# Three batches of probability-value products per kv head instead of seven

## The chip, the cores and the metric

The kernel runs on the 8 cores of one Trainium2 chip, one launch, and no core talks to another. The time is the device time of the slowest core in microseconds (us). The engines are called by the names of the profile: PE (TensorE), PEld (its weight loads), DVE (VectorE), ACT (ScalarE), POOL (GpSimd), SP (SyncE, which here only issues DMAs). Cores 0 to 3 lie on one die, 4 to 7 on the other.

## The reference, cut to what matters

Input is x of shape (2, 1024, 512). The layer is

```
h = layernorm(x)
q, k, v = h Wq^T, h Wk^T, h Wv^T        32 query heads, 8 kv heads, head size 16
q, k = rope(q), rope(k);  each kv head serves 4 query heads
p = softmax(causal(q k^T / 4))          over 1024 keys
x = x + (p v) Wo^T
x = x + (silu(layernorm(x) Wg^T) * (layernorm(x) Wu^T)) Wd^T     1376 inner features
```

The change touches `p v` only, and of that only the order in which it is issued.

## The kernel before, in words

Four cores share one of the two sequences. Each core computes keys and values of all 1024 tokens and the queries of its own 256, which are spread over the sequence (32 tokens out of each 128), so that every core has the same causal work. A kv head is then, for a core, 4 query heads x 256 tokens = 1024 columns against 8 key tiles of 128.

**Attention** is a loop over the kv heads n = 0..7 that is written out by hand in PE's program. PE issues in this order and never out of it. The pieces are:

- **U0 to U10**, the eleven score units of a head (`exp_scores`, L1264 and L1267, the second being the causal mask that is added with an identity matmul). A unit holds up to 512 columns of keys-times-queries. Key tile 0 has units U0 and U1, tile 1 has U2 and U3, tile 2 U4 and U5, tile 3 U6 and U7, tile 4 U8, tile 5 U9, tiles 6 and 7 together U10. Units go through a ring of three PSUM banks: PE may write a unit when ACT has read the one three places before (`ring_room`).
- **exp** on ACT (`exp_unit`, L724) turns a unit into `probs`. These have room for 4 steps (PRING), so that ACT's exp of a step waits until the products of the step four before are done (`pv_done`).
- **V0 to V6**, the products of probabilities and values (`times_values`, L1287; in the last head L1293): V0 to V5 for key tiles 0 to 5, V6 for tiles 6 and 7. One tile is 4 fp32 matmuls of 32 output rows each, one per query head, that lie side by side in the array; the trace shows each of them as two records, so a tile stands there as "x8". They add up in one bank (`o_ps`), which ACT copies out after V6 (`copy_o`, L749 and L750, at U2 of the next head).
- **maxima**: softmax needs each row's maximum ahead of its exp. PE computes plain scores one and two heads ahead (`max_scores`, L1237), DVE reduces them (L964, eight tiles per head, widths 1024 down to 128), and POOL splits the result into three bf16 parts (`split_neg_max`, L545 to L553, five small operations).
- **the turn** (`turn`, L1251), after U6: PE transposes these parts for the next head. It takes a place in the ring. ACT copies it (L734) and issues a small DMA (L737, 6 KB) that puts it as three extra rows under the next head's queries, `q_stack`. U0 of the next head waits for that DMA.

So there is a loop between the engines in every head: maxima of tile 0 (issued after U2) -> DVE -> POOL -> turn -> ACT -> DMA -> U0 of the next head.

In the last head PE also projects the finished pairs of heads (L1305) after U3, U5 and U7, and DVE normalises the last head at its end (L1057 to L1075). The feed-forward part follows (L1394, L1406), PE alone setting its pace. POOL's `normalise_pair` (L566) of a pair must be done before ACT may copy out the first head of the next pair.

Of the kernel before, what the change touches and what calls it, by code (L numbers as in the profile page):

```python
# [35 lines left out]
NH, NKV = 32, 8  # L36
# [37 lines left out]
UNITS = [(j, [u]) for j in range(ST - 2) for u in STEPS[j]] + [(ST - 2, STEPS[ST - 2])]  # L74
NU, NS = len(UNITS), len(STEPS)
# [34 lines left out]
RING_AT = {what: i for i, what in enumerate(RING)}  # L110
LAST_UNIT = {j: max(e for e in range(NU) if UNITS[e][0] == j) for j in range(NS)}

MAX_AFTER = {0: [(1, 3)], 1: [(1, 2), (1, 1)], 2: [(1, 0)], 3: [(2, 7)], 4: [(2, 6)], 6: [(2, 5)], 8: [(2, 4)]}


# [22 lines left out]
def build(nc, x_keys, x_own, wqkv_t, wo_t, wgu_t, wd_t, cos_t, sin_t, masks, v_rows, out):  # L138

    with ExitStack() as ctx:  # L140
# [219 lines left out]
        def probs_of(n, j, t):  # L360

            t0 = STEPS[j][0][0]
            at = 0 if t == t0 else width(t0)
            return probs[:, (NS * n + j) % PRING, at:at + width(t)]
# [763 lines left out]
        def _(pe):  # L1128
# [90 lines left out]
            def max_scores(n, g):  # L1219
                i, s = max_at(n, g), n % SLOTS  # L1220
                if g == ST - 1:
                    if n:
                        pe.wait_ge(k_in[n > 1], 16 * PARTS)
                        pe.wait_ge(stack_done, n)
                    else:
                        pe.wait_ge(k_first_copied, HALVES)
                        pe.wait_ge(q_first_copied, 2)

                if i == 0:
                    pe.wait_ge(const_set, 2)  # L1230
                if max_room(i):
                    pe.wait_ge(max_read, max_room(i))
                w = P * (g + 1)
                b0 = CHUNK * max_banks(g, ST - 1 - g)[0]
                for k0 in range(0, w, CHUNK):
                    k1 = min(w, k0 + CHUNK)
                    mm = pe.matmul(max_ps[:, b0 + k0:b0 + k1], q_stack[s][0:STACK, g * GCOLS:(g + 1) * GCOLS],  # L1237
                                   k_stack[0:STACK, n, k0:k1], start=True, stop=True)
                mm.then_inc(scores_max, 1)
# [7 lines left out]
            def turn(n):  # L1247
                i = RING_AT["turn", n, 0]
                ring_room(i)
                pe.wait_ge(neg_split, 5 * (n + 1))  # L1250
                pe.transpose(ring_ps[i % ERING][0:PARTS * ST, 0:P // 2].bitcast(BF16), neg_max[:, :, :].rearrange("p m g -> p (m g)"),  # L1251
                             ident16[:, :]).then_inc(ring_filled, 1)

            def exp_scores(n, e):
                i, s = RING_AT["exp", n, e], n % SLOTS
                ring_room(i)
                if n == 0 and e < 2:
                    pe.wait_ge(neg_first_copied, e + 1)
                if n and e == 0:
                    pe.wait_ge(neg_in[s], neg_count(n))  # L1260
                at = 0
                for t, q0, cols in UNITS[e][1]:
                    diagonal = q0 == GCOLS * t
                    mm = pe.matmul(ring_ps[i % ERING][:, at:at + cols], k_stack[0:STACKM, n, t * P:(t + 1) * P],  # L1264
                                   q_stack[s][0:STACKM, q0:q0 + cols], start=True, stop=not diagonal)
                    if diagonal:
                        mm = pe.matmul(ring_ps[i % ERING][:, at:at + GCOLS], ident16[:, :], hidden[:, :], start=False, stop=True)  # L1267
                    at += cols
                mm.then_inc(ring_filled, 1)

            def times_values(n, j):
                tiles = list(dict.fromkeys(t for t, _, _ in STEPS[j]))
                pe.wait_ge(ring_read, RING_AT["exp", n, LAST_UNIT[j]] + 1)
                if j == 0 and n == 0:
                    pe.wait_ge(v_copied, 2 * HALVES)
                    pe.wait_ge(rotated, len(ROPES))
                if j == 0 and n >= 1:
                    pe.wait_ge(o_copied, 2 * n)
                if j == 0 and n == NKV - 1:
                    pe.wait_ge(max_read, ST * NKV)  # L1280
                for t in tiles:
                    v = v_all[:, t, n // 2, 2 * (n % 2):2 * (n % 2) + 2, :].rearrange("p b d -> p (b d)")
                    for h in range(GH):
                        head = probs_of(n, j, t).rearrange("p (g h r) -> p g h r", h=GH, r=GR)[:, :, h, :]
                        rows = slice(h * 2 * HD, (h + 1) * 2 * HD)
                        if n < NKV - 1:
                            mm = pe.matmul(o_ps[rows, GR * t:].rearrange("p (g r) -> p g r", r=GR), v, head,  # L1287
                                           start=(t == 0), stop=(t == ST - 1), skip_group_check=True)
                            continue
                        for a in range(OT):  # L1290
                            g0, g1 = max(t, a * ST // OT), (a + 1) * ST // OT
                            if g0 < g1:
                                mm = pe.matmul(o_last[a][rows, GR * (g0 - a * ST // OT):].rearrange("p (g r) -> p g r", r=GR), v,  # L1293
                                               head[:, g0 - t:g1 - t, :], start=(t == 0), stop=(t == g1 - 1),
                                               skip_group_check=True)
                mm.then_inc(pv_done, 1)

            def project(pair, a):

                if pair == 0 and a == 0:  # L1300
                    pe.wait_ge(wo_lo_done, KT)
                    pe.wait_ge(max_read, ST * NKV)
                pe.wait_ge(attn_lo_done, pair + 1 + (a if pair == LAST_PAIR else 0))
                for p, (o, w) in enumerate(((attn_hi, wo_hi), (attn_hi, wo_lo), (attn_lo, wo_hi))):
                    mm = pe.matmul(y_ps[a], o[:, pair, a * P:(a + 1) * P], w[:, pair, :],  # L1305
                                   start=(pair == 0 and p == 0), stop=False, skip_group_check=True)
                return mm

            def residual(a):
                pe.wait_ge(own_in, 16)  # L1310
                return pe.matmul(y_ps[a], ident[:, :], own[:, a, :], start=False, stop=False, skip_group_check=True)
# [49 lines left out]
            for n in range(NKV):  # L1361
                for e in range(NU):
                    exp_scores(n, e)
                    for ahead, g in MAX_AFTER.get(e, []):
                        if n + ahead < NKV:
                            max_scores(n + ahead, g)
                    if e == TURN_AFTER and n + 1 < NKV:
                        turn(n + 1)
                    j = UNITS[e][0]
                    if e == LAST_UNIT[j] and j >= 2:  # L1370
                        times_values(n, j - 2)
                    if e < 2 and n >= 1:
                        times_values(n - 1, NS - 2 + e)
                    if n == NKV - 1 and e in (3, 5, 7):
                        for a in range(OT):
                            project((e - 3) // 2, a)
            times_values(NKV - 1, NS - 2)
            times_values(NKV - 1, NS - 1)
            residual(1)
            project(LAST_PAIR, 0)  # L1380
            residual(0).then_inc(y_done, 1)
# [94 lines left out]
```

## Time and profile before

| | us |
|---|---|
| median of 3 runs | 199.43 |
| lowest and highest | 197.96, 201.12 |
| profiled execution: span of the slowest core (core 3) | 198.4 |
| its other cores | 193.3 to 198.3 |
| PE busy, of the span | 166.3 (84%) |
| DVE, ACT, POOL busy | 121.4, 103.7, 86.2 |
| the three 1264/1237/1287 groups of PE | 32.1 + 27.2 + 24.7 |

No time is listed for the profiled execution apart from its span. On core 3, attention's loop runs from 60.9 us, where the keys have landed, to 137 us. All times of rows are microseconds from the span's start. In a timeline, a row merges like instructions that follow each other: the first number is the start of the first, the second the time to the end of the last, "xN" how many, and in brackets how long the engine had been idle, and for whom. Ends of matmuls are modelled, so a matmul's length is longer than its place in the sequence: what a piece costs PE is read from start to start.

### The profile page before, as it was taken

To read this page: it belongs to the slowest core of one execution; us is meant where nothing else is said; L and a number is where in the kernel's file an instruction comes from. 1 tells how busy PE (TensorE), PEld (TensorE's weight loads), DVE (VectorE), ACT (ScalarE), POOL (GpSimd) and SP (SyncE) were. 2 spreads that over 40 slices of the span, in tenths; PEclk is the share of its full clock that TensorE was granted. 3 is DMA by queue.
4 is the path that set the end of the run, shared out by engine and by line. 5 is a ranking of instruction groups with operands and counts; after the bars stand their busy time and mean duration, and the time that the engine had idled before them with its cause. 6 is when DMAs were issued, how large, how long until landed. Compare 5 with 4: busy or idle time off the path is not lost.

```text
span 198.4 us, 3847 instructions; the slowest of 8 cores (193.3 to 198.4 us)
## 1 busy us (share of the span) xinstructions
PE 166.3 (84%) x1388; PEld 111.7 (56%) x1388; DVE 121.4 (61%) x279; ACT 103.7 (52%) x219; POOL 86.2 (43%) x130
## 2 busy tenths in 40 slices
PE   5379986899407998959999996989679999999993
PEld 4267765586102443314344342555379999999992
DVE  2389698696714494965769956934843555664222
ACT  3389536815401687735597776665574444343121
POOL 8892579302060263462054627645000555666300
PEclk9999999999955999985999999999979999999998
DMA  5998000574880013449092950484200451000002
GB/s 126 280 288 285 2 5 0 191 147 113 158 141 1 1 43 94 116 128 297 21 241 85 241 184 3 143 229 132 85 3 0 106 134 41 0 0 2 3 0 106
DMA packets 21728, 20.71 MB, mean 104 GB/s; under 512 B 2461, under 2 KB 16285, under 8 KB 21709
## 3 DMA queue, kind: packets, MB, share of 16 engines
q1 hardware_dynamic: 21520, 20.42, 37.7%
q8 instruction: 11, 0.18, 0.4%
q10 hardware_dynamic: 189, 0.04, 0.1%
q14 instruction: 8, 0.07, 0.1%
HBM read 18.32 MB, written 2.10 MB: 103 GB/s over the span
## 4 chain that ended last, share of the span: by engine, by line
PE 55%; DMA 16%; DVE 8%; POOL 6%; issue 6%; SPq 5%; ACT 3%; ACTq 0%; POOLq 0%
PE banks L1394 17%; PE banks L1264 8%; PE banks L1406 8%; PE banks L1287 7%; PE banks L1237 7%; DMA k_stack<-k_rows_dram 6%; DMA q_stack<-neg_max_t 4%; DMA x_in<-in_x_keys 3%; DMA q_rows_dram<-q_parts 3%; PE banks L1305 2%; SPq L407 2%; DVE stats L865 2%; PE banks L1267 1%; SPq L398 1%; PE banks L1293 1%
## 5 line engine op out<-in xcount | busy, mean ns | idle before, releaser
L964 DVE CUSTOM_DVE_ANT_0 masked<-banks,mask 128x1024 bf16<-128x1024 f32 (+3 forms) x64 | 46.3, 752 | 21.6 <-PE banks L1237 21.3
L724 ACT ACTIVATE probs<-banks 128x512 f32<-128x512 f32 (+3 forms) x88 | 42.8, 524 | 31.7 <-PE banks L1267 26.3
L1264 PE MATMUL banks<-q_stack,k_stack 115*128 115x512 bf16 (+1 forms) x96 | 32.1, 350 | 4.5 <-DMA q_stack<-neg_max_t 3.0
L1237 PE MATMUL banks<-k_stack,q_stack 112*128 112x512 bf16 (+1 forms) x96 | 27.2, 354 | 10.3 <-DMA k_stack<-k_rows_dram 8.2
L1394 PE MATMUL banks<-xn_hi,up_hi 128*128 128x256 f32 (+1 forms) x88 | 25.5, 290 | 0.1
L1394 PE MATMUL banks<-xn_lo,up_hi 128*128 128x256 f32 (+1 forms) x88 | 25.4, 288 | 0.0
L1394 PE MATMUL banks<-xn_hi,up_lo 128*128 128x256 f32 (+1 forms) x88 | 25.3, 288 | 0.0
L1287 PE MATMUL banks<-probs,v_all 128*32 128x256 f32 (+7 forms) x448 | 24.7, 305 | 0.0
L584 POOL CAST wd_hi<-wd_raw 128x512 fp32r<-128x512 f32 (+1 forms) x8 | 9.7, 1211 | 29.6 <-PE banks L1406 29.6
L1264 PEld LDWEIGHTS banks<-q_stack,k_stack 115*128 115x128 bf16 x96 | 9.5, 99 | 22.1 <-ACT probs L724 9.5
L1237 PEld LDWEIGHTS banks<-k_stack,q_stack 112*128 112x128 bf16 x96 | 8.6, 104 | 19.5 <-DMA k_stack<-k_rows_dram 8.5
L1394 PEld LDWEIGHTS banks<-xn_hi,up_hi 128*128 128x128 f32 (+1 forms) x88 | 17.2, 195 | 0.9 <-issue 0.5
L1045 DVE TENSOR_TENSOR up_lo<-up_raw,up_hi 128x1024 fp32r<-128x1024 f32 (+1 forms) x11 | 14.2, 1295 | 5.3 <-ACT up_hi L756 5.2
L1394 PEld LDWEIGHTS banks<-xn_lo,up_hi 128*128 128x128 f32 (+1 forms) x88 | 17.2, 195 | 0.4
L1394 PEld LDWEIGHTS banks<-xn_hi,up_lo 128*128 128x128 f32 (+1 forms) x88 | 17.2, 195 | 0.0
L586 POOL TENSOR_TENSOR wd_lo<-wd_raw,wd_hi 128x512 fp32r<-128x512 f32 (+1 forms) x11 | 14.5, 1325 | 5.7 <-ACT wd_hi L765 5.1
L1115 DVE TENSOR_TENSOR prod<-banks,gate 128x256 f32<-128x256 f32 (+1 forms) x11 | 4.7, 424 | 19.0 <-PE banks L1394 10.2
L1287 PEld LDWEIGHTS banks<-probs,v_all 128*32 128x32 f32 x448 | 8.7, 111 | 10.8 <-issue 5.8
L1267 PE MATMUL banks<-hidden,ident 128*128 128x128 bf16 x64 | 13.7, 227 | 0.0
L756 ACT ACTIVATE up_hi<-up_raw 128x1024 fp32r<-128x1024 f32 (+1 forms) x8 | 8.3, 1038 | 8.9 <-PE banks L1394 8.9
L844 ACT ACTIVATE gate<-banks 128x256 f32<-128x256 f32 (+1 forms) x11 | 4.2, 384 | 15.5 <-PE banks L1394 15.5
L531 POOL TENSOR_TENSOR w_lo<-w_raw,w_hi 128x512 fp32r<-128x512 f32 x6 | 8.6, 1440 | 7.4 <-ACT w_hi L652 7.4
(158 smaller groups left out, 340.6 us busy)
## 6 DMA issues: line engine op xcount, KB each, us to landing
up_raw<-in_wgu_t SPq DMA_DIRECT2D x10, 512.0 KB, 6.2
wd_raw<-in_wd_t SPq DMA_DIRECT2D x10, 256.0 KB, 3.0
x_in<-in_x_keys SPq DMA_DIRECT2D x8, 256.0 KB, 6.9
q_rows<-q_rows_dram SPq DMA_DIRECT2D x8, 192.0 KB, 3.7
k_stack<-k_rows_dram SPq DMA_DIRECT2D x2, 576.0 KB, 9.4
w_raw<-in_wqkv_t SPq DMA_DIRECT2D x1, 1024.0 KB, 10.8
wo_raw<-in_wo_t SPq DMA_DIRECT2D x4, 256.0 KB, 3.8
k_rows_dram<-k_parts SPq DMA_DIRECT2D x2, 384.0 KB, 3.2
```

What stands on the lines that cost most here:

```text
L531: pool.tensor_tensor(w_lo[:, :, cols], w_raw[:, :, cols], w_hi[:, :, cols].bitcast(F32), ALU.subtract).then_inc(w_lo_done, 1)
L584: pool.tensor_copy(wd_hi[0:r, s, :], raw).then_inc(wd_hi_done, 1)
L586: pool.tensor_tensor(wd_lo[0:r, s, :], raw, wd_hi[0:r, s, :].bitcast(F32), ALU.subtract).then_inc(wd_lo_done, 1)
L724: act.activation(probs[:, (NS * n + j) % PRING, at:at + cols], ring_ps[i % ERING][:, 0:cols], ACT.Exp, scale=SCALE).then_inc(ring_read, 1)
L964: dve.tensor_tensor_reduce(masked[:, i % MRING, 0:w], max_ps[:, b0:b0 + w], mask[:, SEQ - w:], 1.0, NEG, ALU.add, ALU.max, maxima[:, n % 2 ...
L1045: dve.tensor_tensor(up_lo[:, s, :, :, 0:r].rearrange("p w k c -> p (w k) c"), up_raw[:, i % URAW, :, :, 0:r].rearrange("p w k c -> p (w k) ...
L1237: mm = pe.matmul(max_ps[:, b0 + k0:b0 + k1], q_stack[s][0:STACK, g * GCOLS:(g + 1) * GCOLS], k_stack[0:STACK, n, k0:k1], start=True, stop= ...
L1264: mm = pe.matmul(ring_ps[i % ERING][:, at:at + cols], k_stack[0:STACKM, n, t * P:(t + 1) * P], q_stack[s][0:STACKM, q0:q0 + cols], start=T ...
L1267: mm = pe.matmul(ring_ps[i % ERING][:, at:at + GCOLS], ident16[:, :], hidden[:, :], start=False, stop=True)
L1287: mm = pe.matmul(o_ps[rows, GR * t:].rearrange("p (g r) -> p g r", r=GR), v, head, start=(t == 0), stop=(t == ST - 1), skip_group_check=True)
L1394: mm = pe.matmul(bank[0:r, :], b[:, s, w, k, 0:r], x[:, k, :], start=(k == 0 and p == 0), stop=(k == KT - 1 and p == 2))
L1406: mm = pe.matmul(y_ps[a], h[0:r, i % 2, a * P:(a + 1) * P], w[0:r, s, :], start=False, stop=(i == IT - 1 and p == 2), skip_group_check=True)
```

## The change

`times_values` is unchanged, and so is every other instruction. Only the places in PE's program at which V0 to V6 are issued change. Before, V0 came after U5, V1 after U7, V2 after U8, V3 after U9, V4 after U10, V5 after the next head's U0 and V6 after its U1. Now V0 and V1 come together after U7, V2 and V3 together after U9, and V4, V5 and V6 together after the next head's U1 (in the last head at its end).

```
+VALUES_AT = {LAST_UNIT[3]: (0, 1), LAST_UNIT[5]: (2, 3)}
+VALUES_LAST = (4, 5, 6)
...
-                    j = UNITS[e][0]
-                    if e == LAST_UNIT[j] and j >= 2:
-                        times_values(n, j - 2)
-                    if e < 2 and n >= 1:
-                        times_values(n - 1, NS - 2 + e)
+                    if e == LAST_UNIT[0] and n >= 1:
+                        for j in VALUES_LAST:
+                            times_values(n - 1, j)
+                    for j in VALUES_AT.get(e, ()):
+                        times_values(n, j)
...
-            times_values(NKV - 1, NS - 2)
-            times_values(NKV - 1, NS - 1)
+            for j in VALUES_LAST:
+                times_values(NKV - 1, j)
```

The head boundary on PE before: the last rows of head 4's V3, U10 and V4, then U0 and U1 of head 5 (L1264 scores, L1267 mask, L1287 products, L1237 scores for maxima).

```order
L1264 MATMUL banks<-q_stack,k_stack 128x128
L1267 MATMUL banks<-hidden,ident 128x128
L1287 MATMUL banks<-probs,v_all 32x128 x4
L1264 MATMUL banks<-q_stack,k_stack 128x512
L1267 MATMUL banks<-hidden,ident 128x128
L1237 MATMUL banks<-k_stack,q_stack 128x512
L1287 MATMUL banks<-probs,v_all 32x96 x4
L1264 MATMUL banks<-q_stack,k_stack 128x512
L1237 MATMUL banks<-k_stack,q_stack 128x384
L1237 MATMUL banks<-k_stack,q_stack 128x256
L1287 MATMUL banks<-probs,v_all 32x64 x4
L1287 MATMUL banks<-probs,v_all 32x32 x4
```

The same boundary of the changed kernel, in which every line number behind the first edit is higher by 2.

```order
L1266 MATMUL banks<-q_stack,k_stack 128x128
L1269 MATMUL banks<-hidden,ident 128x128
L1266 MATMUL banks<-q_stack,k_stack 128x512
L1269 MATMUL banks<-hidden,ident 128x128
L1239 MATMUL banks<-k_stack,q_stack 128x512
L1266 MATMUL banks<-q_stack,k_stack 128x512
L1239 MATMUL banks<-k_stack,q_stack 128x384
L1239 MATMUL banks<-k_stack,q_stack 128x256
L1289 MATMUL banks<-probs,v_all 32x128 x4
L1289 MATMUL banks<-probs,v_all 32x96 x4
L1289 MATMUL banks<-probs,v_all 32x64 x4
L1289 MATMUL banks<-probs,v_all 32x32 x4
```

V4 has moved behind U0 and U1, and V4, V5 and V6 are one run of 16 matmuls.

The middle of head 5 on PE before: U5, V0, U6, two pieces of maxima, the turn, U7, V1.

```order
L1264 MATMUL banks<-q_stack,k_stack 128x256
L1287 MATMUL banks<-probs,v_all 32x256 x4
L1264 MATMUL banks<-q_stack,k_stack 128x512
L1267 MATMUL banks<-hidden,ident 128x128
L1237 MATMUL banks<-k_stack,q_stack 128x512
L1237 MATMUL banks<-k_stack,q_stack 128x256
L1251 MATMUL banks<-ident,neg_max 24x128
L1264 MATMUL banks<-q_stack,k_stack 128x128
L1287 MATMUL banks<-probs,v_all 32x224 x4
```

The middle of head 5 on PE of the changed kernel.

```order
L1266 MATMUL banks<-q_stack,k_stack 128x256
L1266 MATMUL banks<-q_stack,k_stack 128x512
L1269 MATMUL banks<-hidden,ident 128x128
L1239 MATMUL banks<-k_stack,q_stack 128x512
L1239 MATMUL banks<-k_stack,q_stack 128x256
L1253 MATMUL banks<-ident,neg_max 24x128
L1266 MATMUL banks<-q_stack,k_stack 128x128
L1289 MATMUL banks<-probs,v_all 32x256 x4
L1289 MATMUL banks<-probs,v_all 32x224 x4
```

V0 has moved from ahead of U6 and the turn to behind both, and runs on into V1.

## Rows read from the trace of the kernel before

**Rows 1.** Spans and mean granted TensorE clock of cores (of eight).

```profile
core 0: 193.3 us, clock 0.974
...
core 3: 198.4 us, clock 0.946
```

**Rows 2.** Timeline of PE on core 3, head 4 and start of head 5.

```profile
99.64 0.39 PE L1264 MATMUL banks<-q_stack,k_stack 115*128 115x512 bf16 x1
...
103.24 0.64 PE L1287 MATMUL banks<-probs,v_all 128*32 128x256 f32 x8
103.81 0.39 PE L1264 MATMUL banks<-q_stack,k_stack 115*128 115x512 bf16 x1
...
104.52 0.23 PE L1251 MATMUL banks<-ident,neg_max 128*24 128x128 bf16 x1
...
107.44 0.22 PE L1267 MATMUL banks<-hidden,ident 128*128 128x128 bf16 x1
107.59 0.43 PE L1287 MATMUL banks<-probs,v_all 128*32 128x128 f32 x8
107.95 0.39 PE L1264 MATMUL banks<-q_stack,k_stack 115*128 115x512 bf16 x1
...
109.44 0.38 PE L1287 MATMUL banks<-probs,v_all 128*32 128x64 f32 x16
109.76 0.39 PE L1264 MATMUL banks<-q_stack,k_stack 115*128 115x512 bf16 x1
...
110.84 0.59 PE L1237 MATMUL banks<-k_stack,q_stack 112*128 112x512 bf16 x2 [0.41 <-DVE maxima L964]
```

**Rows 3.** Timeline of POOL on core 3: the split of maxima.

```profile
102.37 0.23 POOL L545 TENSOR_SCALAR neg_max<-maxima 128x8 bf16<-128x8 f32 x1 [1.36 <-DVE maxima L964]
...
103.58 0.23 POOL L553 TENSOR_SCALAR neg_max<-max_rest 128x8 bf16<-128x8 f32 x1
...
122.09 0.23 POOL L553 TENSOR_SCALAR neg_max<-max_rest 128x8 bf16<-128x8 f32 x1
```

**Rows 4.** Timeline of ACT on core 3, heads 4 and 7.

```profile
102.31 1.74 ACT L724 ACTIVATE probs<-banks 128x512 f32<-128x512 f32 x4
...
105.14 0.73 ACTq L737 DMA_DIRECT2D q_stack<-neg_max_t  x1
...
128.78 0.48 ACT L749 ACTIVATE o_sums<-banks,half_rows 128x256 f32<-128x256 f32 x1 [1.45 <-POOL attn L566]
```

**Rows 5.** Chain of waits, core 3: start, length, what.

```profile
73.95 3.39 DMA q_stack<-neg_max_t
...
83.17 5.12 DMA q_stack<-neg_max_t
```

**Rows 6.** Timeline of DVE on core 3: maxima of heads 5 and 6.

```profile
102.20 0.08 DVE L964 DVE_READ_ACCUMULATOR2_ANT maxima<- 128x1 f32 x1
102.58 1.23 DVE L964 CUSTOM_DVE_ANT_0 masked<-banks,mask 128x1024 bf16<-128x1024 f32 x1 [0.30 <-PE banks L1237]
...
111.17 0.08 DVE L964 DVE_READ_ACCUMULATOR2_ANT maxima<- 128x1 f32 x1
```

**Rows 7.** Timeline of PE on core 3: other heads.

```profile
88.43 0.59 PE L1264 MATMUL banks<-q_stack,k_stack 115*128 115x512 bf16 x1 [2.37 <-DMA q_stack<-neg_max_t]
...
116.84 0.39 PE L1264 MATMUL banks<-q_stack,k_stack 115*128 115x512 bf16 x1
...
122.47 0.22 PE L1251 MATMUL banks<-ident,neg_max 128*24 128x128 bf16 x1 [1.07 <-POOL neg_max L553]
...
130.16 0.28 PE L1264 MATMUL banks<-q_stack,k_stack 115*128 115x256 bf16 x1 [0.93 <-ACT probs L724]
```

**Rows 8.** Busy time by stretch: PE, PEld, DVE, ACT, POOL, PEclk, DMA; first core 3.

```profile
88.20:94.80 6.60, 6.37 (x41) 2.54 (x41) 3.14 (x10) 3.50 (x7) 2.22 (x8) 0.50 0.84 237
...
core 5: us, PE busy (x) PEld busy (x) DVE busy (x) ACT busy (x) POOL busy (x), PEclk, DMA share, GB/s
118.20:121.90 3.70, 2.05 (x20) 0.71 (x21) 2.07 (x4) 2.83 (x8) 3.04 (x6) 0.99 0.07 28
121.90:125.30 3.40, 3.40 (x29) 0.72 (x22) 3.23 (x6) 1.49 (x5) 0.75 (x2) 0.50 0.10 13
```

## The prediction, as it was put on record

> **What bounds the kernel now.** I read the spans of the cores first, since the time is that of the slowest: core 3 has 198.4 us, core 0 193.3, at a lower mean clock on core 3 [rows 1]. Next comes PE's timeline through one head. Head 4 runs from its U0 at 99.64 to the next U0 at 107.95, 8.31 us, without one idle gap in brackets [rows 2]: inside such a head PE is the bound. But the loop through the other engines lies close under it. POOL ends its split at 103.81 (103.58 + 0.23) and the turn is issued at 104.52, 0.71 us later [rows 2, 3]; where the turn really waits for POOL, it follows by 0.15 (122.47 against 122.32) [rows 3, 7]. So the turn has only 0.56 us of true slack. The DMA that follows it is issued at 105.14, and U0, which needs it, starts at 107.95 with no wait, so it lands within 2.81 us there [rows 2, 4]. In the chain of waits the same DMA takes 3.39 and 5.12 us at the next two heads' starts earlier on [rows 5], and PE stands still for 2.37 us before 88.43 [rows 7].
>
> **What a batch costs.** V4 has 128 columns per head and takes 0.36 us from start to start (107.59 to 107.95). V0 has 256 and takes 0.57. That is 0.21 us for 128 columns, so 0.15 us of V4's 0.36 belongs to no column. V6 has two tiles, 64 and 32 columns, as x16: 0.32 us (109.44 to 109.76) [rows 2]. By columns it should be 0.16, so it too pays 0.16 once, not twice. Ahead of a batch there is a gap as well: the mask matmul at 107.44 is 128 bf16 columns, 0.05 us by the rate of 4 cycles a column for V (0.21/128/4), so it frees the array at about 107.50, and V4 starts at 107.59. Each batch thus costs 0.15 + 0.09 = 0.24 us beyond its columns, and I take that as the price of one batch boundary. Bounds: 0.15 if the gap ahead stays for another reason, 0.24 otherwise. Four batches fewer a head are 0.96 us of PE's time.
>
> A rule speaks against this saving. The Trainium skill, TensorEngine Tiling (Array Packing), section Instruction Overhead, puts about 60 cycles on each matmul; merging batches removes no matmul, so by it the sum would be zero. The x16 row is against it, as shown: eight more records cost only their columns.
>
> **What moves, part by part, for a head where PE is the bound.**
>
> - From U0 to the turn: V5, V6 and V0 were three batches, now V4 to V6 are one (-0.48), V0's columns leave (-0.43), V4's come (+0.21): -0.70 on PE. U2, after which the last maxima are issued, stays where it was (-0.03: V4's columns in, one boundary out), so DVE and POOL deliver no earlier. Only the slack of 0.56 can be taken. U0 to turn goes from 4.88 to 4.32. V0 was cover for that wait; once it is gone, POOL is the bound.
> - ACT ends its run of four exps at 104.05, 4.41 after U0 [rows 4]. The last of them is U5's, and U7's scores need its bank, so U7 starts at about 4.5; exp of U6 then ends near 4.9, and the DMA is issued near 5.1, 0.40 earlier than the 5.50 of before, not 0.56.
> - From the turn to the next U0: four batches become two (-0.48), V0's columns come (+0.43), V4's leave (-0.21), ACT costs 0.02: -0.24. Next U0 at 7.5, 2.4 us after the DMA's issue. Where the DMA needs the full 2.81, the head gains 0.40 instead of 0.80. I take 0.80, since nothing in the row says that it used its whole time; 0.40 is the low end.
> - The exps' waits for `pv_done`: V0 now comes before U8, V1 with it, V2 before U10. Exp of U8, U9 and U10 need just these, and their scores are issued later still. Cost nothing; if a batch came one unit later, ACT would stop for its 1 us.
>
> **The sum, on core 3.**
>
> - Head 0, from 60.9 us: three boundaries fewer and V4 out before the next U0: -0.93. Turn and DMA have room.
> - Heads 1 and 2 end on the slow DMAs of rows 5. They gain what its issue gains: -0.40 each.
> - Head 3 runs mostly at the half level, 1.2 GHz, granted clock 0.50 from 88.2 to 94.8 [rows 8]: 0.80 becomes about -1.2.
> - Heads 4 and 5 share a bound on DVE. It starts head 6's maxima at 102.58, 2.94 after U0 of head 4, gated by PE, and reads the last at 111.17 [rows 6], busy throughout; PE already waited 0.41 for it at 110.84 [rows 2]. That stays. POOL (1.6 us from DVE's read) and the 0.15 put the turn at 13.36 after U0 of head 4. Before it was at 13.77: 116.84 - 99.64 - 3.43, the turn-to-U0 time of rows 2. So -0.41, and -0.24 after the turn: -0.65 for both heads where PE alone would give 1.92. PE's wait at 110.84 grows from 0.41 to about 1.4 us.
> - Head 6: the turn waits for POOL already, 1.07 us before 122.47 [rows 7]. Nothing is gained; the wait grows to some 1.7. The 0.24 behind it is given back, because head 7's exps start only after ACT's copy at 128.78, which waits for POOL [rows 4].
> - Head 7, from 130.16 [rows 7] PE is packed again: V0 with V1 and V2 with V3 are two boundaries, -0.48. V4 to V6 wait for their exps as before, and DVE's last normalisation follows V3.
>
> Sum -4.06. Against it I set one new stretch of half clock. Core 5 shows it: PE busy 2.05 of 3.70 us up to 121.9, then 3.40 us at 0.50 [rows 8]. That idle time is the one which grows, and core 3 has the same one. 3.4 us at half level is 1.7 us less work, the upper end, zero is the lower; part of it is hidden behind the wait at 128.78, and I take 0.7. Net -3.36: a span of 195.0. The median of the runs lies 1.03 above the profiled span (199.43 to 198.4), so I forecast **196.1 us**, 1.7% below.
>
> **Rivals.**
>
> - **Full saving on PE.** 32 batch boundaries go, 7.7 us: 191.7. For it: PE is 84% busy and heads like head 4 are packed. Against it: the slack of 0.56 and DVE's 8.6 us. Chance 0.08.
> - **Hidden anyway.** The batches are not on the path: POOL, the DMA and DVE take back all but head 7's and head 0's parts, or the cost is per matmul, or the compiled order does not run the batches on without a break. 198.0 to 199.5. For it: five of eight heads touch such a bound. Against it: V0's place on PE before the turn, which is before the bound. Chance 0.22.
> - **Slower: the clock.** Every PE wait gets longer (2.37 before U0 of head 3, 0.41 at 110.84, 1.07 at the turn), while the work between gets denser. After the 2.37 us the clock fell for 6.6 us, and that head took 11.21 us (88.43 to 99.64) against 8.31: 2.9 us for one fall [rows 2, 7, 8]. From two new falls of that length on the core that sets the end, 5.8 us against 4.06, the change is slower: 201.2; with three, 204.1. For it: core 5's row. Against it: on core 3 the 1.07 us wait, and on core 0, judging by its mean clock of 0.974, the waits of all heads, brought no long fall. Chance 0.12. The Trainium skill, TensorE: Matmul & The Clock Gate, section A second HAM failure mode: psum-queue depth-cycling, has short idles between groups of matmuls switch the clock back and forth; here that would be this rival, and the granted clock at the turn of head 6 is the row to look at.
> - My forecast, with one short fall or none: 194.3 to 197.8. Chance 0.58.
>
> **How the numbers follow.** The range has to take in the forecast's own span, which already holds the sum without a fall (199.43 - 4.06 = 195.4), widened below for waits that bind less than I take, and above for the hidden case: 193.4 to 199.6. Full saving and the clock case lie outside, with the edges of the others some 0.2. About 2%, 4 us, is what a measurement can tell from no change. Faster by over 2% needs less than 195.4: the full saving and 0.4 of my own case, 0.30. Slower by over 2% needs three falls: 0.04. The rest, 0.66.
>
> **What would show it.** In the changed profile, in head 4: U0 to turn about 4.3 and the turn now waiting for POOL in brackets; 7.5 us a head; V0 and V1 as one row from start to start near 0.95. Before L1239 of head 5, a wait for DVE of about 1.4 us. Starts of heads 2 and 3 still on the DMA. The PE clock row at the turn of head 6. The forecast is wrong if V batches still cost 0.24 each, if U0 waits for the DMA in every head, or if the granted clock is 0.50 over more than one further stretch.

## The result, and the profile after

| us | before | after |
|---|---|---|
| median of 20 runs each | 199.31 | 198.01 |
| lowest and highest | 197.03, 210.84 | 195.83, 202.3 |
| ratio, 95% interval | | 0.9939 (0.991 to 0.9968) |
| profiled execution: span of the slowest core | 198.4 | 195.1 |
| profiled execution: mean of the eight spans | 195.8 | 193.5 |
| PE busy on the slowest core (core 3, then core 7) | 166.3 | 159.4 |
| the products' group of PE (L1287, now L1289) | 24.7 | 19.1 |

The change makes the kernel 0.6% faster, where 1.7% was forecast. Some executions run in a second, slower state, with a lower granted clock on one die: the medians of this text contain them, the ratios with their intervals and the mean spans leave them out. Spans of after, answering [rows 1]:

```profile
core 0: 195.0 us, clock 0.954
...
core 3: 191.6 us, clock 0.961
...
core 7: 195.1 us, clock 0.956
```

The forecast for the span was 195.0, and the slowest core has 195.1. That is luck, in two ways. The sum was made for core 3, which was to fall by 3.36 us; core 3 fell by 6.8, to 191.6, and other cores, 7 and 0, now end last. And the executions differ: the profiled execution of after took 197.09 us, 2.0 more than its slowest span. The execution that was profiled before, whose slowest span was 198.4, must then have taken about 200.4 (an estimate from that offset), 1.0 above its median, while that of after lies 0.9 below its own.

Where the time went, as means over the eight cores of each profiled execution, worked out from the starts of the first U0 of each head (head 0 from the moment the keys land, head 7 up to DVE's last normalisation):

| head | 0 | 1 | 2 | 3 | 4 | 5 | 6 | 7 |
|---|---|---|---|---|---|---|---|---|
| before | 8.16 | 8.95 | 10.15 | 9.25 | 8.36 | 9.32 | 8.96 | 11.04 |
| after | 7.23 | 7.81 | 11.53 | 8.28 | 7.86 | 8.78 | 9.52 | 10.75 |
| forecast change | -0.93 | -0.40 | -0.40 | -1.2 | -0.65 with head 5 | | 0, and +0.7 for the clock | -0.48 |
| measured change | -0.93 | -1.14 | +1.38 | -0.97 | -0.50 | -0.54 | +0.56 | -0.29 |

Six of the eight heads gain; heads 2 and 6 give 1.94 back. A light head on PE, head 4 on core 3, answers [rows 2] (columns as there):

```profile
94.32 0.38 PE L1266 MATMUL banks<-q_stack,k_stack 115*128 115x512 bf16 x1
...
95.39 0.76 PE L1289 MATMUL banks<-probs,v_all 128*32 128x128 f32 x32
96.09 0.39 PE L1266 MATMUL banks<-q_stack,k_stack 115*128 115x512 bf16 x1
...
98.52 0.50 PE L1239 MATMUL banks<-k_stack,q_stack 112*128 112x512 bf16 x2
98.95 0.23 PE L1253 MATMUL banks<-ident,neg_max 128*24 128x128 bf16 x1
99.11 0.23 PE L1266 MATMUL banks<-q_stack,k_stack 115*128 115x128 bf16 x1
99.27 1.02 PE L1289 MATMUL banks<-probs,v_all 128*32 128x256 f32 x16
100.22 0.39 PE L1266 MATMUL banks<-q_stack,k_stack 115*128 115x512 bf16 x1
...
101.09 0.80 PE L1289 MATMUL banks<-probs,v_all 128*32 128x192 f32 x16
101.83 0.28 PE L1266 MATMUL banks<-q_stack,k_stack 115*128 115x256 bf16 x1
...
102.13 0.38 PE L1266 MATMUL banks<-q_stack,k_stack 115*128 115x512 bf16 x1
```

Start to start, V4 to V6 take 0.70 us, V0 with V1 0.95, V2 with V3 0.74. For 320, 480 and 352 columns at 0.21/128 that is 0.53, 0.79 and 0.58 plus one time 0.16 to 0.18 each. The price per batch holds. The Trainium skill, TensorEngine Tiling (Array Packing), Instruction Overhead, puts about 60 cycles on each matmul; here the 32 records of one batch carry 0.18 us beyond their columns in all, so as a price that each of them adds, the measurement decides against it. U0 to the turn is 4.63 (before 4.88, forecast 4.32), the turn to the next U0 is 3.18 (3.43, forecast 3.19), the head 7.81 (forecast 7.5). Seven cores show 7.81 in head 4, and all eight in head 1.

Why the turn isn't at 4.32: timelines of DVE and of PE's weight loads (PEld) on the same core.

```profile
97.23 1.22 DVE L966 CUSTOM_DVE_ANT_0 masked<-banks,mask 128x1024 bf16<-128x1024 f32 x1 [0.30 <-PE banks L1239]
98.38 0.08 DVE L966 DVE_READ_ACCUMULATOR2_ANT maxima<- 128x1 f32 x1
```

```profile
98.52 0.11 PEld L1239 LDWEIGHTS banks<-k_stack,q_stack 112*128 112x128 bf16 x2 [0.41 <-DVE maxima L966]
```

The columns of plain scores that stand ahead of the turn (tile 5 of the head after next, "x2" at 98.52) go into a bank that DVE must have read. It has read it at 98.46. POOL, which I had named as the bound, ended at 98.45 (98.22 + 0.23 in its last row), 0.50 us ahead of the turn at 98.95, where 0.15 is enough:

```profile
98.22 0.23 POOL L555 TENSOR_SCALAR neg_max<-max_rest 128x8 bf16<-128x8 f32 x1
```

### The profile page after: what moved, and what is told of

Read it like the earlier page. It is cut to its first block, busy times and chain, and to the rows that moved or that the text cites. A ratio compares the mean times of both kernels' runs of the same rounds, so it can differ in the third digit from the quotient of the medians.

```text
span 195.1 us, 3847 instructions; the slowest of 8 cores (191.6 to 195.1 us)
## 1 busy us (share of the span) xinstructions
PE 159.4 (82%) x1388; PEld 113.5 (58%) x1388; DVE 120.1 (62%) x279; ACT 102.8 (53%) x219; POOL 86.1 (44%) x130
## 4 chain that ended last, share of the span: by engine, by line
PE 45%; DMA 18%; DVE 11%; issue 7%; POOL 7%; SPq 6%; ACT 4%; POOLq 0%; DVEq 0%; ACTq 0%
PE banks L1396 16%; PE banks L1408 8%; DMA k_stack<-k_rows_dram 7%; PE banks L1239 5%; PE banks L1266 4%; DMA q_rows_dram<-q_parts 4%; PE banks L1289 4%; DMA x_in<-in_x_keys 3%; SPq L409 3%; PE banks L1307 2%; DMA q_stack<-neg_max_t 2%; SPq L400 2%; DMA q_rows<-q_rows_dram 2%; DVE masked L966 2%; DVE stats L867 2%
## 5 line engine op out<-in xcount | busy, mean ns | idle before, releaser
L726 ACT ACTIVATE probs<-banks 128x512 f32<-128x512 f32 (+3 forms) x88 | 41.1, 525 | 29.1 <-PE banks L1269 20.3
L1266 PE MATMUL banks<-q_stack,k_stack 115*128 115x512 bf16 (+1 forms) x96 | 30.9, 354 | 3.0 <-DMA q_stack<-neg_max_t 1.8
L1396 PE MATMUL banks<-xn_hi,up_hi 128*128 128x256 f32 (+1 forms) x88 | 24.9, 283 | 0.4 <-DVE xn_lo L1107 0.4
L1396 PE MATMUL banks<-xn_lo,up_hi 128*128 128x256 f32 (+1 forms) x88 | 24.8, 282 | 0.0
L1289 PE MATMUL banks<-probs,v_all 128*32 128x256 f32 (+7 forms) x448 | 19.1, 302 | 0.0
L588 POOL TENSOR_TENSOR wd_lo<-wd_raw,wd_hi 128x512 fp32r<-128x512 f32 (+1 forms) x11 | 15.4, 1404 | 5.6 <-ACT wd_hi L767 5.0
L1396 PEld LDWEIGHTS banks<-xn_hi,up_hi 128*128 128x128 f32 (+1 forms) x88 | 16.6, 189 | 1.0 <-issue 0.6
L1047 DVE TENSOR_TENSOR up_lo<-up_raw,up_hi 128x1024 fp32r<-128x1024 f32 (+1 forms) x11 | 13.6, 1240 | 5.2 <-ACT up_hi L758 5.1
L1289 PEld LDWEIGHTS banks<-probs,v_all 128*32 128x32 f32 x448 | 10.8, 113 | 6.1 <-issue 2.0
L1141 PE MATMUL banks<-ident,xn 128*128 128x128 f32 x32 | 7.1, 361 | 5.1 <-ACT xn L664 5.1
## 6 DMA issues: line engine op xcount, KB each, us to landing
w_raw<-in_wqkv_t SPq DMA_DIRECT2D x1, 1024.0 KB, 11.1
```

The lines of the kernel that those rows point to most:

```text
L588: pool.tensor_tensor(wd_lo[0:r, s, :], raw, wd_hi[0:r, s, :].bitcast(F32), ALU.subtract).then_inc(wd_lo_done, 1)
L726: act.activation(probs[:, (NS * n + j) % PRING, at:at + cols], ring_ps[i % ERING][:, 0:cols], ACT.Exp, scale=SCALE).then_inc(ring_read, 1)
L1047: dve.tensor_tensor(up_lo[:, s, :, :, 0:r].rearrange("p w k c -> p (w k) c"), up_raw[:, i % URAW, :, :, 0:r].rearrange("p w k c -> p (w k) ...
L1396: mm = pe.matmul(bank[0:r, :], b[:, s, w, k, 0:r], x[:, k, :], start=(k == 0 and p == 0), stop=(k == KT - 1 and p == 2))
```

## What stands in head 2

Chain of waits of after on core 3 (start, length, what), the stretch that ends in head 2:

```profile
67.92 0.68 POOL q_parts L528
68.62 0.63 SPq L400
69.30 0.61 SPq L400
69.94 3.15 DMA q_rows_dram<-q_parts
73.11 0.59 SPq L409
73.74 0.58 SPq L409
74.36 3.57 DMA q_rows<-q_rows_dram
78.30 0.68 DVE masked L966
79.61 0.61 PE banks L1239 x2
```

Timelines of DVE and PE at its end:

```profile
77.95 0.43 DVE L975 COPY q_stack<-q_rows 112x1024 bf16<-112x1024 bf16 x1 [3.77 <-DMA q_rows<-q_rows_dram]
...
79.61 0.59 PE L1239 MATMUL banks<-k_stack,q_stack 112*128 112x512 bf16 x2 [2.66 <-DVE maxima L966]
```

The query rows of heads 4 and 5 are made late: ACT copies their parts after U7 and U10 of head 0 (`LATE_PARTS`), POOL rotates them, SP stores them to DRAM and loads them again, 9.3 us from 68.62 to 77.93. DVE, which takes them in order between its maxima, waits 3.77 us for them; before it waited 2.56, and its copy began at 78.33 instead of 77.95:

```profile
78.33 0.43 DVE L973 COPY q_stack<-q_rows 112x1024 bf16<-112x1024 bf16 x1 [2.56 <-DMA q_rows<-q_rows_dram]
```

So the rows come 0.38 us earlier, while head 2's U0 comes 2.97 earlier (74.51 against 77.48), and PE waits longer. In the mean over the cores, U0 to the turn in head 2 grew from 5.35 to 6.87 us, while the turn to the next U0, the stretch with the small DMA, went from 4.81 to 4.66. What heads 0 and 1 had gained is spent there.

## The experiments

Each run stands against the kernel before on the same chip. The changed kernel itself ran beside f1, f2 and f4 only (as f3), so e1 to e4 and g1 to g4 are not compared with it by time. "Mean span" is the mean of the eight cores' spans over the timed runs; it holds somewhat steadier than the slowest of eight.

**e1: only the late part.** Kernel before, V4 to V6 in one run after the next head's U1.

```
-                    if e == LAST_UNIT[j] and j >= 2:
+                    if e == LAST_UNIT[j] and 2 <= j < NS - 1:
-                    if e < 2 and n >= 1:
-                        times_values(n - 1, NS - 2 + e)
+                    if e == LAST_UNIT[0] and n >= 1:
+                        for jj in (4, 5, 6):
+                            times_values(n - 1, jj)
```

> Only V4, V5 and V6 are issued together after the next head's U1; V0 to V3 stay apart as before. Theory A (a ring between PE and DVE holds the turn: the scores for the second head ahead, columns 1024, are issued after U3, DVE needs 1.2 us for their maximum, and only then may PE issue the third piece, which stands before the turn): U0 to turn 4.62 us instead of 4.88, since V0 still stands before the turn and the bound allows 0.26; turn to next U0 3.43 - 0.24 - 0.21 = 2.98; a head 7.60 us, less than the 7.81 of the full change. Time at or below the full change, 0.990 to 0.995 of the kernel before. Theory B (the full change saves less because a batch boundary is worth less than 0.24): two of four boundaries gone, a head about half way, 8.06 us, and ratio near 0.997.

Measured: 199.88, ratio 0.9985 (0.9935 to 1.0034). Light head 7.84: U0 to the turn 4.85, the turn to U0 2.98. The 7.60 was a miscount of mine: only one boundary goes before the turn while V4's 0.21 us of columns comes in, so that stretch stays, and the piece behind it gives the 0.45. This part alone brings a light head to within 0.03 of the full change. But the time of the kernel moves by less than its interval can show, and heads 1 and 2 stay at 9.01 and 10.05 (8.95 and 10.15 before).

**e2: only the early part.** Kernel before, V0 with V1 after U7, V2 with V3 after U9.

```
+                    for j in {LAST_UNIT[3]: (0, 1), LAST_UNIT[5]: (2, 3), LAST_UNIT[6]: (4,)}.get(e, ()):
+                        times_values(n, j)
```

> Only V0 with V1 (after U7) and V2 with V3 (after U9) are merged; V4, V5 and V6 stay where they were. Theory A: V0 leaves the stretch before the turn, where the ring with DVE allows only 0.26 of the 0.67 us that this frees, so U0 to turn 4.63; turn to next U0 3.43 + 0.43 - 0.48 = 3.38; a head 8.01 us against 8.31 before: ratio 0.997 to 1.000. Theory B: half way, 8.06 us, split evenly over both stretches.

Measured: 199.3, ratio 0.9925 (0.9871 to 0.9978). Light head on core 7 on PE:

```profile
94.68 0.39 PE L1264 MATMUL banks<-q_stack,k_stack 115*128 115x512 bf16 x1
...
99.35 0.23 PE L1251 MATMUL banks<-ident,neg_max 128*24 128x128 bf16 x1
...
102.97 0.39 PE L1264 MATMUL banks<-q_stack,k_stack 115*128 115x512 bf16 x1
```

8.29 against 8.31: two boundaries fewer, and a light head gains 0.02. V0 was cover for the wait before the turn; without it PE waits, and U0 to the turn is 4.67. The turn to the next U0 is 3.62, not 3.38: only one of the two boundaries goes from behind the turn, and 3.43 + 0.43 - 0.24 is 3.62. So the price of 0.24 comes out here too, as in e1. The gain of this run lies in heads 0 to 2 instead (means 7.29, 8.63, 9.72).

**e3: what stands before the turn.** The change, with tile 5's plain scores after U7 instead of after U6.

```
-... 4: [(2, 6)], 6: [(2, 5)], 8: [(2, 4)]}
+... 4: [(2, 6)], 7: [(2, 5)], 8: [(2, 4)]}
```

> The full change, with the third piece of scores for maxima (768 columns for the second head ahead) issued after U7 instead of after U6, so that it stands behind the turn. Theory A: the turn no longer waits for DVE's first maximum; the next bounds are POOL's split (0.50 us of slack, 0.14 needed) and ACT; U0 to turn 4.3 instead of 4.63, a head 7.5 us. Rival (ACT's exps hold U6 and the turn anyway): U0 to turn stays at 4.5 to 4.63 and a head at 7.7 to 7.8. In time at most 1 us below the full change under A, since heads 1 to 3 wait for transfers.

Measured: 197.66, ratio 0.9879 (0.9765 to 0.9993). PE on core 3:

```profile
92.66 0.38 PE L1266 MATMUL banks<-q_stack,k_stack 115*128 115x512 bf16 x1
...
96.94 0.22 PE L1253 MATMUL banks<-ident,neg_max 128*24 128x128 bf16 x1 [0.15 <-POOL neg_max L555]
...
100.45 0.38 PE L1266 MATMUL banks<-q_stack,k_stack 115*128 115x512 bf16 x1
```

With the columns gone the turn comes at 4.28 and now it waits for POOL, as the prediction had it at 4.32. But the head is still 7.78, not 7.5: the columns are only moved behind the turn, and what the turn gains they cost. Two bounds stand 0.35 us apart. As to the time, only four executions stand behind the ratio; it does not tell this run from the changed kernel.

**e4: fill the wait of head 6.** The change, with nine transposes of 128 fp32 columns, whose result nobody reads, in PE's wait before the turn of head 6.

```
+                    if e == TURN_AFTER and n == NKV - 2:
+                        pe.wait_ge(max_read, ST * (NKV - 1) + 5)
+                        for _ in range(9):
+                            pe.transpose(ps[:, 0, 0:P], ident[:, :], ident[:, :])
```

> The full change, with nine 128-column matmuls into a free bank issued before the turn of head 6, about 1 us, while PE waits there for POOL. Theory C (the longer wait makes the granted clock fall to half in or after head 6, and this costs part of the gain on the cores that set the end): the half-clock stretches between 110 and 126 us, which five of eight cores show in the profile of the change, are on at most one core; head 6 takes 8.5 us on nearly all cores, and the time is 0.3 to 1 us below the full change. Rival: head 6's fall is hidden by the wait for POOL in head 7, and the time stays within 0.3 us.

Measured: 197.25, ratio 0.9865 (0.9763 to 0.9967), from four executions, too few to tell it from the changed kernel; its profile is of the longest, 200.64 us. The traces say more. Core 4 by stretch, columns as in [rows 8]; first the change without filler, where PE waits 1.48 us before the turn at 114.98:

```profile
112.00:115.00 3.00, 0.85 (x6) 0.26 (x4) 1.83 (x2) 2.25 (x6) 2.57 (x6) 0.97 0.03 12
115.00:118.40 3.40, 3.40 (x26) 1.29 (x30) 2.77 (x6) 0.97 (x3) 1.21 (x2) 0.52 0.03 7
```

and with it:

```profile
112.00:115.00 3.00, 2.32 (x18) 1.50 (x18) 2.51 (x8) 2.92 (x7) 1.96 (x3) 1.00 0.29 101
115.00:118.40 3.40, 2.91 (x42) 1.36 (x41) 2.00 (x4) 1.41 (x5) 1.84 (x5) 1.00 0.03 7
```

PE is busy for 0.85 of 3 us, and the granted clock falls to 0.52, the 1.2 GHz level, for the next 3.4; busy for 2.32, it stays at 2.4 GHz. In the change six cores have such a stretch behind the turn of head 6, and their head 6 takes 9.68 to 9.98 us against 8.49 on the other two cores. Before, core 5 alone had it [rows 8]. With the filler no core has one behind that turn; two cores (1 and 6) have one ahead of it, after PE waited 2.7 and 2.0 us for the small DMA at U0 of head 6. The Trainium skill, TensorE: Matmul & The Clock Gate, section A second HAM failure mode: psum-queue depth-cycling, has frequent short idles between groups of matmuls switch the clock back and forth; the rows agree in that a short idle goes with a fall, though here it is a single one.

**f1, f2, f3, f4: the late query rows.** Before (f1) and the change (f2) with the parts of heads 4 and 5's rows made after U2 and U3 of head 0; the change again (f3); f2 with the filler of e4 (f4).

```
-        LATE_PARTS = {(0, 7): (4, 0), (0, 10): (4, 1), (1, 7): (5, 0), (1, 10): (5, 1)}
+        LATE_PARTS = {(0, 2): (4, 0), (0, 3): (4, 1), (1, 7): (5, 0), (1, 10): (5, 1)}
```

> The kernel before, with ACT's two parts of the query rows for heads 4 and 5 moved from after U7 and U10 of head 0 to after its U2 and U3, into the time in which PE waits for the keys. Theory D (in the first three heads the store and load of these query rows set the pace, so that what PE gains there is given back in head 2): here the rows are late by little, DVE waited 2.6 us for them but PE only 0.2 to 1.5, so head 2 falls from 10.15 to about 9.5 us in the mean over cores, and the mean span by 0.5 us; ratio 0.996 to 1.0. Rival E (head 2 of the change is long for another reason, the 6 KB transfer or the clock): head 2 stays at 10.1.

> The changed kernel with the same edit. Theory D: the wait of 2.7 us before the first scores for maxima of head 2 goes, U0 to turn in head 2 falls from 6.3 to 7.7 to about 4.7, and head 2 from 11.5 to 9.0 to 9.5 us in the mean; mean span 1.5 to 2.2 us below the changed kernel in this call, and the ratio to the kernel before 0.98. So the change is worth more with early rows than without them, by about 1.2 us. Rival E: head 2 stays above 11 us.

> The changed kernel as it is, on the chip of the other three. Both theories: mean span about 2 us below the kernel before, time about 1.2 us below it (ratio 0.994).

> The changed kernel with early query rows and with nine idle matmuls before the turn of head 6. Theory C with D: beside what the early rows bring, head 6 takes 8.5 us instead of 9.5 in the mean, heads 6 and 7 together 0.8 us less, and the time is the lowest so far, 0.975 of the kernel before. Rival (head 7's wait for POOL hides the fall of the clock): heads 6 and 7 together within 0.3 us of the run without the nine.

| | median | ratio | mean span | heads 2, 3 |
|---|---|---|---|---|
| before | 199.94 | | 195.28 | 10.15, 9.25 |
| f1 | 199.4 | 0.9966 (0.993 to 1.0002) | 194.70 | 8.41, 10.45 |
| f3 | 199.0 | 0.9857 (0.9781 to 0.9934) | 193.51 | 11.47, 9.11 |
| f2 | 197.91 | 0.9835 (0.9777 to 0.9894) | 192.48 | 7.81, 10.75 |
| f4 | 197.17 | 0.9813 (0.9758 to 0.9868) | 191.72 | 7.81, 11.04 |

(Heads of before are from the profile ahead of the prediction. Only five runs each of f2 to f4 went into the medians, so their ratios are wide.) Head 2 falls to 7.81, a light head: the late rows were the whole of what it took beyond one, 3.7 us in the change. Of these, 2.2 stood before the turn, in DVE's wait for the rows, and 1.5 behind it, where U0 waits for the small DMA; with the rows early both are gone. In f1, the kernel before, head 1 becomes light as well, 8.31 on all eight cores. But head 3 takes 1.6 more, so the mean span of f2 is 1.03 us below f3, not 1.5 to 2.2, and the change is worth 2.2 us of mean span with early rows (f1 to f2) against 1.8 without, not 1.2 more. f4 confirms the filler: no half clock behind the turn of head 6 on any core, and heads 6 and 7 together 19.41 against 20.06 in f2. ACT and SP on core 1 of f2:

```profile
83.36 0.63 ACT L763 ACTIVATE wo_hi<-wo_raw 128x512 fp32r<-128x512 f32 x1 [1.23 <-DMA wo_raw<-in_wo_t]
```

```profile
76.63 1.92 SPq L400 DMA_DIRECT2D q_rows_dram<-q_parts  x3
80.71 1.32 SPq L416 DMA_DIRECT2D wo_raw<-in_wo_t  x2
```

SP issues in order. The weights of the projection are loaded behind the store of the next rows, those of heads 6 and 7, and ACT needs them in head 3.

**g1, g2: all late rows early.** Before (g1) and the change (g2), all four parts on ACT after U3 of head 0, and POOL rotating both groups in head 0.

```
+        LATE_PARTS = {(0, 3): ((4, 0), (4, 1), (5, 0), (5, 1))}
...
-                if n < 2:
-                    late_rotation(LATE[n])
+                if n == 0:
+                    late_rotation(LATE[0])
+                    late_rotation(LATE[1])
```

> The kernel before, with the query rows of heads 4 to 7 all made in the wait for the keys (ACT's four parts after U3 of head 0, POOL's second late rotation behind its first). With heads 4 and 5 early alone, the wait moved on: in head 3 ACT stopped for the raw weights of the projection, whose load SP issues only behind the store of the rows of heads 6 and 7. Theory D2 (one chain on SP: store of the last query rows, then these weights): heads 2 and 3 together fall from 18.9 us with the first half early to about 17.3 in the mean; the mean span is 1.5 to 2 us below the kernel before, the ratio 0.990. Rival (the weights' load is slow by the traffic of the queues, not by its place): 18.5 to 19.

> The changed kernel with the same edit. Theory D2: heads 2 and 3 together near 16.5 us against 18.6 with the first half early and 20.6 without; the change is now worth about 0.5 us in each of heads 1 to 5 and 0.9 in head 0, so the mean span lies 3 us below that of the kernel before with the same edit, and the ratio of the two is near 0.985. Rival: 18.5 us for the two heads, and the change is worth no more than with the first half early.

Measured: g1 197.12, ratio 0.9907 (0.9875 to 0.9939); g2 196.06, 0.9852 (0.9811 to 0.9892), before 198.92 here. Heads 2 and 3 together 17.2 and 16.4, both as expected; head 3 of g2 8.58. The mean span of g1 is only 0.87 below before, not 1.5 to 2; its head 0 takes 9.04 against 8.16. This is the control for head 2: with the late rows out of the way head 2 gains from the change (8.32 to 7.81) instead of losing. Yet g2 to g1 is 0.9944, not 0.985, and 1.58 us of mean span: head 0 takes 9.01 against 9.04, no gain where the change had given 0.93, and head 6 takes 0.71 more, the clock. In head 0 of g2 three cores need 10.6 to 11.1 us and five 7.4 to 8.2. On those three the turn comes 5.4 to 6.1 us after the keys, against 3.6 to 4.1 on the others, since PE waits 1.66 to 2.41 us there for ACT, which does the four early parts first: that is a price of the early rows. Behind it the first small DMA takes 3.9 to 4.8 us from issue to use (2.9 to 3.7 on the others). Half clock lasts 3.4 to 6.8 us longer than the usual 10.2 on these three, but also on core 0, whose head 0 takes 7.87; how much of the rest it makes wasn't separated.

**g3: with the filler.** g2 and e4's filler.

> As the one before, with the nine idle matmuls before the turn of head 6. Theory C: heads 6 and 7 together 0.8 us less, mean granted clock up by 0.01, and the lowest time: 0.97 of the kernel before. Rival: within 0.3 us of the run without them.

Measured: 195.38 (194.27 to 195.97), ratio 0.9814 (0.978 to 0.9848), mean span 190.71 against g2's 191.74 and before's 194.19. Heads 6 and 7 take 19.42 against 20.14, head 6 8.50 on every core. This is the lowest time of all; its ratio is the same as that of f4, and its interval lies below that of the change in the result (0.991 to 0.9968).

**g4: maxima one place earlier.** g3, with all pieces of plain scores but two issued about one unit earlier (the first of them ahead of the loop for head 1).

```
-MAX_AFTER = {0: [(1, 3)], 1: [(1, 2), (1, 1)], 2: [(1, 0)], 3: [(2, 7)], 4: [(2, 6)], 6: [(2, 5)], 8: [(2, 4)]}
+MAX_AFTER = {0: [(1, 2), (1, 1)], 1: [(1, 0)], 2: [(2, 7)], 3: [(2, 6)], 6: [(2, 5)], 8: [(2, 4)], 10: [(2, 3)]}
```

> As the one before, with the scores for the last four maxima of a head issued one unit earlier each (the first after U10 of the head before), so that DVE and POOL end a head's split about 0.5 us earlier, and the first one of the next head after U2. Theory A (the ring of PE, DVE and POOL up to the turn takes what the merged batches free): head 4 falls from 7.81 to 7.45 us, U0 to turn to 4.2 or less. Rival (ACT's exps are the bound right behind it, or DVE with 8.6 us in every second head): head 4 stays above 7.7, heads 4 and 5 together above 16.2 us.

Measured: 199.15, ratio 1.0016 (0.9991 to 1.0041). A light head is 7.65 (U0 to the turn 4.25), not 7.45. POOL now ends 0.79 ahead of the turn, and PE's weight loads wait for DVE's read and then, at the turn, for an exp. Core 0, head 4:

```profile
102.64 0.11 PEld L1241 LDWEIGHTS banks<-k_stack,q_stack 112*128 112x128 bf16 x2 [0.19 <-DVE maxima L968]
103.08 0.09 PEld L1255 LDWEIGHTS banks<-ident,neg_max 128*24 128x24 bf16 x1 [0.32 <-ACT probs L727]
```

Head 6 falls from 8.50 to 7.80, as its turn no longer waits for POOL at all. All of this is lost in head 0: head 1 starts at 74.0 us in the mean against 70.1 in g3. PE and ACT on core 0 of g4:

```profile
69.29 0.28 PE L1255 MATMUL banks<-ident,neg_max 128*24 128x128 bf16 x1 [4.74 <-ACT probs L727]
```

```profile
62.13 0.49 ACT L727 ACTIVATE probs<-banks 128x384 f32<-128x384 f32 x1 [8.94 <-PE banks L1268]
62.51 0.41 ACT L678 ACTIVATE q_parts<-x_in 128x256 bf16<-128x256 f32 x1
```

and ACT on core 0 of g3:

```profile
60.15 0.42 ACT L678 ACTIVATE q_parts<-x_in 128x256 bf16<-128x256 f32 x1 [6.91 <-POOL x_in L515]
```

The early parts stand behind U3's exp. In g3 that exp is done before the keys land. In g4 the scores of head 2's first maximum, which need the keys, now stand ahead of U3 in PE's order, so U3, its exp and all four parts come after the keys, 2.36 us later than in g3, and the turn behind them comes at 69.29 against 66.94.

## Why the prediction was wrong

**The step that failed: heads 1 and 2, forecast -0.40 each, measured -1.14 and +1.38.** I took these two heads for bound by the small DMA of [rows 5]. In head 1 the DMA, from issue to U0, fell from 3.53 to 2.62 us on core 3, and the head became as light as any on all eight cores. ACT's issue of it beside SP's load of the late query rows, core 3, first before and then after:

```profile
73.70 1.81 SPq L407 DMA_DIRECT2D q_rows<-q_rows_dram  x3
```

```profile
73.95 0.73 ACTq L737 DMA_DIRECT2D q_stack<-neg_max_t  x1
```

```profile
73.11 1.81 SPq L409 DMA_DIRECT2D q_rows<-q_rows_dram  x3
```

```profile
71.89 0.73 ACTq L739 DMA_DIRECT2D q_stack<-neg_max_t  x1
```

Before, seven cores issue it between 0.11 us ahead of that load and 0.30 behind it, and their head 1 takes 8.67 to 9.47 us; the eighth, core 7, is 0.20 ahead and has 8.31. In the change it is 0.27 to 1.22 ahead everywhere. On core 3 before, the small DMA is under way while the load keeps the DMA engines busy, to a share of 0.85 in this stretch; in the change it lands ahead of such a stretch:

```profile
75.00:76.00 1.00, 1.00 (x18) 0.27 (x10) 0.77 (x2) 1.00 (x4) 0.60 (x1) 1.00 0.85 242
```

```profile
73.00:74.00 1.00, 1.00 (x21) 0.57 (x18) 0.64 (x1) 0.95 (x3) 0.47 (x2) 1.00 0.03 6
```

In f1 and g1, the old order with these rows loaded earlier, head 1 is 8.31 on every core. So these runs point to the load of the late rows as what made the transfer slow, and to the change as having let it pass ahead; no run moved that load and nothing else. In head 2 the small DMA is still slow behind the turn, as forecast (4.81 and 4.66 us from the turn to U0), but ahead of the turn the bound is another chain, ACT's parts, POOL, SP's store and load of the query rows for heads 4 and 5, pinned to the end of head 0 and 9.3 us long. It stood in the trace of before, DVE waiting 2.56 us for `q_rows` at 78.33, and the prediction has no term for it. f1, f2, g1 and g2 show it by taking it away: head 2 falls to 8.41, 7.81, 8.32, 7.81. The two heads give +0.24 instead of -0.80, a miss of 1.04 us.

**Second: the light head, 7.5 forecast, 7.81 measured.** The step "only the slack of 0.56 can be taken" named the wrong bound. The turn waits for the plain scores ahead of it, those for DVE's 1.22 us read, and only 0.35 us behind that comes POOL (e3), then ACT (g4). PE frees 0.70 us there and 0.25 is taken (e2: of 0.48, 0.02 for the head). The part behind the turn was right, 0.25 against 0.24. In head 4 the two add up to -0.50 where -0.80 had been taken for light heads. In the sum that size stands behind the term of head 3 only.

**Heads 4 and 5, forecast -0.65, measured -1.04 in the mean and -0.85 on core 3.** The bound by DVE across the two heads was put too tight. PE's wait for it in head 5, forecast at 1.4 us, is 0.57 on core 3:

```profile
105.14 0.59 PE L1239 MATMUL banks<-k_stack,q_stack 112*128 112x512 bf16 x2 [0.57 <-DVE maxima L966]
```

From its start on head 6's maxima to the end of the last read DVE takes 8.32 us (97.23 to 105.55), not 8.67 (102.58 to 111.25). One copy makes the difference, first before and then after:

```profile
108.37 1.23 DVE L973 COPY q_stack<-q_rows 112x1024 bf16<-112x1024 bf16 x1
```

```profile
103.02 0.89 DVE L975 COPY q_stack<-q_rows 112x1024 bf16<-112x1024 bf16 x1
```

Why it was shorter is open.

**Head 6 and the clock, forecast 0 and +0.7: the mechanism held, and it is wider.** The wait of the turn for POOL grew from 1.07 us to 1.48 (forecast 1.7) on every core, and the fall of the clock, which I had set against one core, came on six. All runs together, by that wait and by the granted clock of the 3.4 us behind the turn (0.50 to 0.71 where it fell, 1.00 elsewhere):

| wait before the turn of head 6, us | runs | cores of eight with the fall |
|---|---|---|
| 1.07 | before, e1, f1, g1 | 1, 2, 4, 1 |
| 1.48 | after, e2, e3, f2, f3, g2 | 6, 5, 8, 5, 8, 6 |
| 0.49, behind the nine transposes | e4, f4, g3 | 0, 0, 0 |
| none, with the nine transposes | g4 | 0 |

So a wait of 1.07 is not safe either: f1 has the fall on four cores, where the profile of before showed one. (One core of f2 waited 1.80.) Heads 6 and 7 together give +0.27 in the mean against +0.22 of my terms. Since the time is the slowest of eight cores, six cores with such a fall cost more than one. It is the rival on the slower side, at one fall per core: too few to turn the sign.

**Right:** the price of a batch boundary, 0.24, in the change, e1 and e2; the direction; head 3, -0.97 in the mean. Part of that one is a matter of where half clock falls: on core 3 it takes 7.98 instead of 11.21, as its stretch at half clock is gone. Head 0, -0.93 in the mean as forecast, is in part luck: on core 3, for which the term was made, it was -0.39, and from g1 to g2 0.03.

**The sum** was made from a core whose profiled execution was 1.0 us above the median. By core means the measured terms are -2.4 us of the profiled pair, and the timed means of f3 against its before give -1.8. The slowest spans of the pair differ by 3.3, the medians by 1.3: the pair was one execution about 1.1 above the median of before's 20 runs and one 0.9 below that of after. From the forecast's -3.36 to the pair's -2.4 it is 0.93 us: the two heads that failed make 1.04, the other terms together 0.11 the other way. From -2.4 to the medians' -1.3 it is as much again, and that no experiment separated.

## What to carry to other kernels

Before one engine's saving is put down for a head, follow in the trace every other queue that is pinned to an earlier event (here SP's store and load of rows, two heads back), and ask how much sooner its user will now arrive, and what each transfer will now meet on its way. A light stretch that looks bound by one engine can have a second and third bound 0.3 us behind: price the saving by the first of them, and test by moving what stands ahead of the waiting instruction. Where the time is the slowest of many cores, a wait that grows by 0.4 us on each may cost a half-clock stretch on most of them; nine idle matmuls gave 0.7 us back in heads 6 and 7 (f4, g3).

## What was not expected of the hardware

- 1.48 us of PE idle before the turn was followed by a stretch at the 1.2 GHz level on 38 of 48 cores (six profiles), 1.07 us of idle on 8 of 32 (four profiles), and 0.49 us behind nine idle matmuls on none of 24.
- The same 6 KB DMA took 2.34 to 2.8 us from issue to use in quiet stretches, and 3.5 to 5.3 when rows or weights were under way (2.62 and 3.82 on core 3 at two successive heads of after). In head 1, issued 0.20 us or more ahead of the rows' load it was quick on all nine cores, issued later on none of seven.
